# One-hots made by ScalarE, and shorter VectorE products, in a graph network on one core

## The diff under test

In the first spline pass, ScalarE makes the one-hots of tiles 4 to 7 of each group (four squares of the node number's difference, then one relu of one minus the square), VectorE those of tiles 0 to 3. In `local_phase` ScalarE makes all one-hots in this way, and VectorE only the messages. The products of `spline_conv` are cut in two each, those of `nine_kernels` in four, and the reduction over nine kernels becomes four additions.

```diff
--- before.py
+++ after.py
@@ -710,7 +710,7 @@
                     def _(sp):
                         env["sp"](sp)
 
-        local_sems = {k: sem("local_" + k) for k in ["window", "products"] + [f"{k}{x}" for k in ("message", "onehot", "scattered")
+        local_sems = {k: sem("local_" + k) for k in ["window", "products", "squared"] + [f"{k}{x}" for k in ("message", "onehot", "scattered")
                                                                                for x in range(3)]}
 
         def zero_local_sems(sp):
@@ -724,6 +724,7 @@
             ROUNDS = TE // G // 3
             rows = carve(EP, [3, G, run])
             local = carve(EP, [3, G, P])
+            square = carve(EP, [3, G, P], BF16)
             s = dict(local_sems, **{f"rows{x}": sem(f"{name}_rows{x}") for x in range(3)})
             env = dict(rows=rows, F=F, G=G, s=s)
             if message:
@@ -742,15 +743,24 @@
                             gp.indirect_dma_start(rows[:, x, k, :], None, table, bass.IndirectOffsetOnAxis(
                                 ap=idx[:, g * G + k:g * G + k + 1], axis=0)).then_inc(s[f"rows{x}"], 16)
 
-                @block.vector
-                def _(v):
-                    with v.Fori(0, ROUNDS) as i:
+                @block.scalar
+                def _(a):
+                    with a.Fori(0, ROUNDS) as i:
                         for x in range(3):
                             g = 3 * i + x
-                            v.wait_ge(s[f"scattered{x}"], i + 1)
-                            v.tensor_tensor(local[:, x], bc(iota_n[:, None, :], [EP, G, P]),
-                                            bc(srcl[:, bass.ds(g * G, G)][:, :, None], [EP, G, P]), ALU.is_equal).then_inc(s[f"onehot{x}"], 1)
-                            if message:
+                            a.wait_ge(s[f"scattered{x}"], i + 1)
+                            for k in range(G):
+                                o = a.activation(square[:, x, k, :], iota_n[:, :], ACT.Square, bias=srcl[:, bass.ds(g * G + k, 1)], scale=-1.0)
+                            o.then_inc(s["squared"], 1)
+                            a.wait_ge(s["squared"], g + 1)
+                            a.activation(local[:, x], square[:, x], ACT.Relu, bias=1.0, scale=-1.0).then_inc(s[f"onehot{x}"], 1)
+
+                if message:
+                    @block.vector
+                    def _(v):
+                        with v.Fori(0, ROUNDS) as i:
+                            for x in range(3):
+                                v.wait_ge(s[f"scattered{x}"], i + 1)
                                 env["message"](v, env, x, i)
 
                 @block.tensor
@@ -862,6 +872,8 @@
         local = carve(EP, [2, D1, P])
         bask = carve(EP, [2, D1, KN + 1])
         bask2 = carve(EP, [2, D1, 25])
+        DV = D1 // 2
+        square = carve(EP, [2, D1 - DV, P], BF16)
         assert at[0] <= TE * 9
         at[0] = after_hats
         w1 = carve(KN + 1, [64])
@@ -881,6 +893,18 @@
             @block.gpsimd
             def _(gp):
                 gp.iota(last_i, [[0, 1]], base=0, channel_multiplier=1).then_inc(s["number"], 1)
+
+            @block.scalar
+            def _(a):
+                with a.Fori(0, PAIRS1) as i:
+                    for x in range(2):
+                        a.wait_ge(s[f"scattered{x}"], i + 1)
+                        for k in range(DV, D1):
+                            o = a.activation(square[:, x, k - DV, :], iota_n[:, :], ACT.Square,
+                                             bias=srcl[:, bass.ds((2 * i + x) * D1 + k, 1)], scale=-1.0)
+                        o.then_inc(s["squared"], 1)
+                        a.wait_ge(s["squared"], 2 * i + (x + 1))
+                        a.activation(local[:, x, DV:D1], square[:, x], ACT.Relu, bias=1.0, scale=-1.0).then_inc(s[f"onehot{x}"], 1)
 
             @block.vector
             def _(v):
@@ -896,8 +920,8 @@
                         v.wait_ge(s[f"scattered{x}"], i + 1)
                         v.tensor_tensor(bask2[:, x].rearrange("p g (a b) -> p g a b", b=5), bc(hats[:, here, 0, :, None], [EP, D1, 5, 5]),
                                         bc(hats[:, here, 1, None, :], [EP, D1, 5, 5]), ALU.mult).then_inc(s["products"], 1)
-                        v.tensor_tensor(local[:, x], bc(iota_n[:, None, :], [EP, D1, P]),
-                                        bc(srcl[:, here][:, :, None], [EP, D1, P]), ALU.is_equal).then_inc(s[f"onehot{x}"], 1)
+                        v.tensor_tensor(local[:, x, 0:DV], bc(iota_n[:, None, :], [EP, DV, P]),
+                                        bc(srcl[:, bass.ds((2 * i + x) * D1, DV)][:, :, None], [EP, DV, P]), ALU.is_equal)
                         v.wait_ge(s["products"], 2 * i + (x + 1))
                         v.tensor_tensor(bask[:, x, :, 0:KN].rearrange("p g (a b) -> p g a b", b=5), bc(bask2[:, x, :, :, None], [EP, D1, 25, 5]),
                                         bc(hats[:, here, 2, None, :], [EP, D1, 25, 5]), ALU.mult).then_inc(s[f"message{x}"], 1)
@@ -908,9 +932,10 @@
                 with pe.Fori(0, PAIRS1) as i:
                     for x in range(2):
                         to = offsets(pe, (2 * i + x) * D1, D1)
-                        pe.wait_ge(s[f"onehot{x}"], i + 1)
                         pe.wait_ge(s[f"message{x}"], i + 1)
                         for k in range(D1):
+                            if k == DV:
+                                pe.wait_ge(s[f"onehot{x}"], i + 1)
                             mm = pe.matmul(flat[0:KN + 1, bass.ds(to[k], P)], bask[:, x, k, :], local[:, x, k, :], start=False, stop=False,
                                            skip_group_check=True)
                         mm.then_inc(s[f"scattered{x}"], 1)
@@ -997,8 +1022,9 @@
                 prod = prods[:, x]
                 v.wait_ge(s[f"rows{x}"], 16 * G * i + 16 * G)
                 for d1 in range(2):
-                    o = v.tensor_tensor(prod[:, :, 4 * d1:4 * d1 + 4], rows[:, x, :, line * d1:line * d1 + 4 * F].rearrange(
-                        "p g (k f) -> p g k f", k=4), bc(weights[:, :, 4 * d1:4 * d1 + 4, None], [EP, G, 4, F]), ALU.mult)
+                    for few in (slice(0, G // 2), slice(G // 2, G)):
+                        o = v.tensor_tensor(prod[:, few, 4 * d1:4 * d1 + 4], rows[:, x, few, line * d1:line * d1 + 4 * F].rearrange(
+                            "p g (k f) -> p g k f", k=4), bc(weights[:, few, 4 * d1:4 * d1 + 4, None], [EP, G // 2, 4, F]), ALU.mult)
                 o.then_inc(s["products"], 1)
                 v.wait_ge(s["products"], 3 * g + 1)
                 for n, half in enumerate((4, 2)):
@@ -1523,10 +1549,18 @@
                 weights = basis9[:, bass.ds(g * G, G), :].rearrange("p g k -> p (g k)")
                 prod = prods[:, x]
                 v.wait_ge(s[f"z{x}"], 16 * G * i + 16 * G)
-                v.tensor_tensor(prod, rows[:, x].rearrange("p g (k f) -> p (g k) f", k=9), bc(weights[:, :, None], [EP, G * 9, C]),
-                                ALU.mult).then_inc(s["products"], 1)
-                v.wait_ge(s["products"], g + 1)
-                v.tensor_reduce(msg[:, x], prod.rearrange("p (g k) f -> p g f k", k=9), AX.X, ALU.add).then_inc(s[f"message{x}"], 1)
+                for few in range(4):
+                    here = slice(few * G * 9 // 4, (few + 1) * G * 9 // 4)
+                    o = v.tensor_tensor(prod[:, here], rows[:, x, few * G // 4:(few + 1) * G // 4].rearrange("p g (k f) -> p (g k) f", k=9),
+                                        bc(weights[:, here, None], [EP, G * 9 // 4, C]), ALU.mult)
+                o.then_inc(s["products"], 1)
+                v.wait_ge(s["products"], 4 * g + 1)
+                by_kernel = prod.rearrange("p (g k) f -> p g k f", k=9)
+                for n, half in enumerate((4, 2, 1)):
+                    v.tensor_tensor(by_kernel[:, :, 0:half], by_kernel[:, :, 0:half], by_kernel[:, :, half:2 * half], ALU.add
+                                    ).then_inc(s["products"], 1)
+                    v.wait_ge(s["products"], 4 * g + n + 2)
+                v.tensor_tensor(msg[:, x], by_kernel[:, :, 0], by_kernel[:, :, 8], ALU.add).then_inc(s[f"message{x}"], 1)
 
             env["message"] = message
```

## The computation

```python
def spline_conv(x, row, col, basis, idx, W, b):
    z = jnp.einsum('ni,kio->nko', x, W).reshape(N * K, Fout)      # K = 125 kernels
    gathered = z[col[:, None] * K + idx]                          # 8 corners of each edge
    msg = jnp.einsum('es,eso->eo', basis, gathered)
    out = jax.ops.segment_sum(msg, row, num_segments=N)
    deg = jax.ops.segment_sum(jnp.ones_like(msg[:, 0]), row, num_segments=N)
    return out / jnp.maximum(deg, 1.0)[:, None] + b
...
h = elu(spline_conv(ones, row, col, basis, idx, stn1_w, stn1_b))   # first spline pass
h = elu(spline_conv(h, row, col, basis, idx, stn2_w, stn2_b))      # second, 64 channels
...
return spline_conv(x, row, col, basis2, idx2, conv_w, conv_b)      # third, 32 channels
...
messages = jnp.einsum('ek,ei,kio->eo', basis, x[row], weight)      # nine kernels
out = jnp.zeros(...).at[col].add(messages)
...
numerator = spmm(ones) * spmm(mask * x)                            # spmm: gather, scale, segment_sum
denominator = spmm(mask)
```

## The kernel as it stood

| | |
|---|---|
| Median of three executions | 9893.12 us (9891.65 to 9899.06) |
| The profiled execution: time, span | 9879.64 us, 9878.1 us |
| Busy: TensorE, VectorE, ScalarE, GpSimd | 49%, 62%, 32%, 61% of the span |
| First spline pass (1290 to 1556 us) | 102 groups, 2.6 us each |
| Second spline pass (2380 to 3560 us) | VectorE busy 1063.42 of 1180.00 us, GpSimd 935.12 us for 805 gathers, ScalarE 0 |
| Third spline pass (6400 to 7200 us of it) | VectorE busy 409.52 of 800.00 us, GpSimd 629.42 us for 561 gathers, ScalarE 0 |
| Third layer (7495 to 8710 us) | VectorE busy 1113.66, ScalarE 779.94, GpSimd 945.86 of 1215.00 us |
| Last layer (8800 to 9800 us of it) | VectorE busy 117.25 of 1000.00 us, GpSimd 762.29 us for 781 gathers |

### Profiler output for the unedited kernel

How to read it: one execution, slowest core, us unless ns; L and a number is a source line. 1 busy time by engine, 2 the same in 40 slices (tenths; PEclk the granted TensorE clock), 3 DMA queues, 4 the chain that set the end, 5 groups by cost and what they waited for, 6 DMA issues and landing times. The chain is left out here.

```text
span 9878.1 us, 87195 instructions
## 1 busy us (share of the span) xinstructions
PE 4816.8 (49%) x22020; PEld 3051.5 (31%) x22027; DVE 6095.4 (62%) x9048; ACT 3117.8 (32%) x7643; POOL 5983.6 (61%) x5692
## 2 busy tenths in 40 slices
PE   6210064654333327777777749333335677743333
PEld 3210053543222223444444423222223333322222
DVE  6100196335989869999999964455547999941111
ACT  0840002331000006777777753000003666620000
POOL 3777500002777737777777730677765777757775
PEclk5555587776555557888888875555557999975555
DMA  1000001998777741111111118655552333320001
GB/s 32 4 4 4 20 0 27 294 293 255 224 222 223 223 116 20 20 20 20 20 20 20 20 9 279 181 162 160 161 140 83 99 99 98 99 32 14 14 14 12
DMA packets 340671, 927.96 MB, mean 94 GB/s; under 512 B 157224, under 2 KB 191296, under 8 KB 327829
## 3 DMA queue, kind: packets, MB, share of 16 engines
q0 software_dynamic: 260032, 608.93, 24.3%
q1 hardware_dynamic: 80552, 318.17, 10.4%
HBM read 641.94 MB, written 284.76 MB: 94 GB/s over the span
## 5 line engine op out<-in xcount | busy, mean ns | idle before, releaser
L742 POOL DMA_INDIRECT work<-z_tab,idxz x1632 | 1860.2, 1140 | 2016.0 <-ACTq L733 1519.3
L695 PE MATMUL ps<-work 128*128 128x391 bf16 x9792 | 1924.3, 358 | 909.1 <-ACT work L658 686.0
L768 PE MATMUL ps<-work 128*64 128x125 f32 (+2 forms) x4896 | 1104.8, 415 | 2340.0 <-DVE work L1007 1637.6
L768 PEld LDWEIGHTS ps<-work 128*64 128x64 f32 (+2 forms) x4896 | 860.0, 190 | 2586.0 <-issue 2502.5
L695 PEld LDWEIGHTS ps<-work 128*128 128x128 bf16 x9792 | 1003.8, 105 | 1836.8 <-ACT work L658 751.9
L658 ACT ACTIVATE work<-work 128x96 bf16<-128x96 bf16 x4488 | 1211.5, 360 | 118.0 <-DVE work L623 114.7
L593 POOL DMA_INDIRECT work<-zl_tab,idx x816 | 954.4, 1170 | 374.5 <-issue 263.1
L1000 DVE TENSOR_TENSOR work<-work,basis 128x1024 f32<-128x1024 f32 x612 | 724.4, 1225 | 647.2 <-DMA work<-z_tab,idxz 646.6
L593 POOL DMA_INDIRECT work<-h_tab,idx x816 | 776.6, 952 | 370.9 <-issue 248.4
L278 POOL DMA_INDIRECT rec_tab<-basis,idx x782 | 778.9, 996 | 351.1 <-issue 246.5
L742 POOL DMA_INDIRECT work<-y_tab,idx x816 | 798.2, 978 | 318.3 <-issue 248.4
(11 more groups left out here) (296 smaller groups left out, 6295.4 us busy)
## 6 DMA issues: line engine op xcount, KB each, us to landing
z_tab<-work SPq DMA_DIRECT2D x100, 1680.0 KB
z_tab<-work SPq DMA_DIRECT2D x100, 700.0 KB
work<-z_tab,idxz POOLq DMA_INDIRECT x1632, 4.0
work<-ew_tab SPq DMA_DIRECT2D x102, 256.0 KB
z_tab<-work SPq DMA_DIRECT2D x100, 195.0 KB
work<-h_tab,idx POOLq DMA_INDIRECT x816
work<-t_tab,idx POOLq DMA_INDIRECT x816
work<-zl_tab,idx POOLq DMA_INDIRECT x816, 2.8
```

The source lines that it names most:

```text
L695: mm = pe.matmul(ps[:, 2 * u + h, 0:HW], w, ohr[:, x, k, h * HW:(h + 1) * HW], start=False, stop=False, skip_group_check=True)
L742: gp.indirect_dma_start(rows[:, x, k, :], None, table, bass.IndirectOffsetOnAxis(ap=idx[:, g * G + k:g * G + k + 1], axis=0)).then_inc(s[f ...
L768: mm = pe.matmul(flat[0:F, bass.ds(to[k], P)], out_of(x, k), local[:, x, k, :], start=False, stop=False, skip_group_check=True)
```

## On the chip

The edit saved 3.4% of the run time.

| | before | after |
|---|---|---|
| Median | 9893.97 us (9891.65 to 9899.06, 4 executions) | 9551.01 us (9542.93 to 9569.02, 4 executions) |
| Ratio, 95% interval | | 0.9655 (0.9638 to 0.9672): faster |
| Span of the profiled execution | 9878.1 us | 9541.2 us |

The span fell by 336.9 us. The stages, each from its first gather to its last (the first pass from its first scatter matmul to its last), gave: first spline pass 262.4 to 230.2 us, second pass 1195.6 to 1097.4, third pass 1159.5 to 1090.5, third layer 1216.6 to 1118.8, last layer 1045.7 to 1017.3. That is 32, 98, 69, 98 and 28 us, 326 in all. The other 11 us lie between the stages.

The account below looks back on a forecast made before the run. The prediction took VectorE to bound the first spline pass and GpSimd's gathers the other four stages. Terms of 35, 125, 30 and 10 us summed to minus 200, taken as 185: 9708 us, range 9590 to 9820.

Parts of the forecast that it names:

- its four terms: First spline pass minus 35 us, second and third passes minus 125, third layer minus 30, last layer 10 us gained.
- its step on the additions: Third layer: the additions, products in form, bring back most of the hold that the four short products give back.
- The first pass, forecast at 35 us less: First spline pass, bounded by VectorE at 2.6 us a group: should fall to about 2.25 us, minus 35 us.
- The gathers of the second and third spline passes, forecast at 125 us less: Second and third spline passes: halved products shorten holds, one-hots hold none; 40% of 316 us, minus 125 us.
- 15 us off its sum: Whole kernel: 185 us taken instead of 200, as held gathers may only move to the additions not cut.
- The third layer, forecast at 30 us less: Third layer: four short products give back about half their hold, additions bring most of that back; minus 30 us.
- the forecast's half: Third layer: the four short products give back about half of the hold on gathers.
- The last layer, forecast at 10 us less: Last layer: it loses its VectorE one-hots, which gives 10 us.
- the forecast's own rule: Gather stages: a gather begun inside a product seemed held until it ended, taking 2.60 us instead of 0.95.
- The strongest way to the other side: Shorter instructions catch as many gathers, third-layer additions one more each, first pass gains nothing: 9990 us; slower given 0.04.

## Review

### Why the prediction missed

The forecast was 9708 us (9590 to 9820); the kernel took 9551.01 us. The direction was right, and so was the mechanism that most of the gain came through, gathers held by VectorE. Three of its four terms were too small, the third layer's because its step on the additions was wrong.

**The cause.** In four of the five stages that the change touches, GpSimd's gathers set the pace. A gather takes 0.946 us of GpSimd and 0.30 us until the next one, unless it begins inside a VectorE instruction that holds it to that instruction's end. `tensor_tensor` instructions with both inputs in SBUF (products, compares, additions) do so. What a gather takes over 0.946 us is called its excess here. The change took such instructions away (one-hots to ScalarE) or cut them, and the gathers of the four stages took 293 us less, of a span that fell by 337 us. An addition of two tiles put into the last layer, with nobody waiting for it, cost 266 us more than a reduction of the same 3.28 us, all of it in the gathers. It is the second input in SBUF that counts: in the first layer of the kernel before, 437 gathers began in `tensor_tensor` products with one factor in PSUM, with 0.2 us or more still to run, and none took over 0.961 us.

The Trainium skill, page "SBUF — State Buffer", section "Who interferes with whom", says that a VectorE instruction with two SBUF inputs contends with a GpSimd instruction that reads SBUF, because its second input comes over the read interface that the two share, and that `tensor_reduce` on trn2 never contends. By that rule the addition holds gathers and the reduction does not; the traces agree (265.2 us against none, and 299 gathers begun inside reductions without one being held). What a gather reads in SBUF is taken to be its indices; no run here tested that.

**The first pass, forecast at 35 us less: right.** It went from 262.4 to 230.2 us, 2.57 to 2.26 us a group. VectorE, busy 259.60 of 266 us before, is busy 206.27 of 236 us, with ScalarE busy 191.79 and TensorE 208.33: the three now stand close together. No run changed this pass alone, but the pass took 261.2 to 262.4 us in the five kernels where it is as before, and 229.5 to 230.2 us in the three where it is changed.

**The gathers of the second and third spline passes, forecast at 125 us less (40% of their 316 us of excess): too small.** They took 167 us less, 53% of it. The forecast took the share of products that a cut would save and treated the one-hots as a side matter. With only the one-hots of these passes and of the last layer moved to ScalarE, their gathers took 153 us less; with only their products cut in two 90 us; both together 167, and 150 and 157 in two more kernels that have both. So nearly all of this term is the one-hots, and no gain by the cut on top of them is clear of the spread. The holds do not add up, for a gather let go earlier or later meets another instruction next. With the one-hots gone, the untouched products of the second pass held gathers for 71 us in place of 138. With the products cut alone, their holds in both passes fell from 221 to 38 us, but the additions behind them, which are not cut, held gathers for 175 us in place of none. The forecast took 15 us off its sum for just that; in the kernel after the additions of these passes held 66 us, and the 167 us are what is left after them.

**The third layer, forecast at 30 us less since the additions would bring most of the hold back: the largest miss.** The stage went from 1216.6 to 1118.8 us, 98 less. The cut gave back somewhat more than the forecast's half: its four parts held gathers for 58 us where the whole product held them for 164. The failed step is the additions. They are of the kind that holds, but they held gathers for only 10 us, and with the product left whole for none. In the trace a gather is let go as the last product ends, and the next begins 1.1 us later (0.81 us of the gather and 0.30 us of issue), in the last tenths of a first addition of 1.23 us, and takes 0.95 us: of the 100 gathers that began in a first addition, 86 did so with less than 0.2 us of it left. The forecast reckoned as if every instruction met the gathers at a random moment. That this regular step is why the additions escape is read from the trace; no run shifted it.

It also did not see that VectorE has little slack in this stage. With the product cut and the reduction kept, VectorE was busy 980.83 of 1000 us and the stage fell by only 48 us; with the additions alone, the product whole, by 3 us (the kernel's ratio was 0.9996, 0.9987 to 1.0006). So the additions were not the cost that they were taken for. They are what lets the cut pay. Of the 50 us that they add to it, 41 are shorter gathers and 8.5 are GpSimd's other idle time: with the reduction kept, the same four parts held gathers for 98 us and not for 58. Why the gathers then meet them more is open.

**The last layer, forecast at 10 us less: 28.** Its 816 gathers took 798.2 us before and 769.8 after, at 943 ns each. The longest before took 1.97 us: the compare of 1.2 us did hold some gathers, 35 of the 816, which the forecast's own rule would have said.

**The strongest way to the other side**, that shorter instructions catch as many gathers and the additions one more each, had its first half right. In the four stages 738 gathers took more than 1.0 us before, and 737 after. But each was held less, 0.71 us in the mean before and 0.31 us after. The additions of the third layer caught 14 gathers in 102 groups and not one in each, and the first pass did gain.

Open: 11 us of the gain lie between the stages. The time at which the second pass begins differed by 14 us among kernels that are the same up to there (2363.1 to 2377.3 us), so that this part needs no cause in the change.

### What to carry to other kernels

Where GpSimd issues gathers back to back, price a VectorE instruction by what it does to them, not by who waits for it: a two-input one can cost most of its length, a reduction of the same length nothing. Compare the gathers' mean with their median first (1170 against 949 ns here), and sum the excess: it is the most that such a change can give back. Then ask where a gather that is let go will start next: the products of the spline passes, cut alone, handed 175 us of holds on to the additions behind them. And ask how much slack VectorE has: in the third layer cutting the holder paid half until the reduction, which held nothing but filled VectorE, was made cheaper too.

### What the runs showed of the hardware

- A gather is held only if it begins inside the VectorE instruction. One under way when the instruction starts goes on at 0.95 us, and an instruction that starts late in a gather is not longer for it: the product of the third layer took 2.546 to 2.560 us in all its 102 executions before.
- Where both start within some 0.05 us of each other the gather can win, and the instruction is longer by some 0.05 us: 16 of the 102 additions of 3.28 us put into the last layer had a gather begin in their first 0.05 us that was not held (0.947 us); those additions took 3.33 us in the median.
- `tensor_tensor` with one input in PSUM held none of 437 gathers that began inside it, with both in SBUF all 79 in the same layer. `tensor_scalar` from fp16 to bf16 (128x782, 0.42 us) held all 198 in two layers.
- A held gather ends 0.81 to 0.83 us after the instruction that held it, whatever that instruction's length (0.75, 1.2, 2.56 and 3.28 us).
- A reduction of 128x2304 into 128x256 with strided reads took 4.12 us, while the four additions that replace it were busy from 7803.32 to 7806.20 us, 2.9 us, their waits for each other included.
- ScalarE made 125-column squares in 0.385 us each by the profile, but eight in a row and the relu took some 3.5 us (2.42 and 1.04), and its being busy cost no gather anything: in the last layer gathers stood at 943 ns with ScalarE making every one-hot.
